# The order of ScalarE's work around the exponentials in the last attention layer's paired heads

**Profile.** How to read it: one execution, slowest core, us unless ns; L and a number is a source line. 1 busy time by engine, 2 the same in 40 slices (tenths; PEclk the granted TensorE clock), 3 DMA queues, 4 the chain that set the end, 5 groups by cost and what they waited for, 6 DMA issues and landing times.

```text
span 3011.0 us, 47914 instructions
## 1 busy us (share of the span) xinstructions
PE 2880.5 (96%) x16037; PEld 2414.1 (80%) x16037; DVE 1806.0 (60%) x3559; ACT 1114.3 (37%) x3622; POOL 1102.4 (37%) x914
## 2 busy tenths in 40 slices
PE   7999999999999998899999999999979999999999
PEld 6888888888887765677788888888767888778787
DVE  6544545444464369888666666667566565565644
ACT  4322222222242257722454444444332233333432
POOL 3433333433312257444232233332266444442221
PEclk9999999999999999999999999999999999999999
DMA  3111101111111111011111111110101111110111
GB/s 124 45 49 41 48 30 41 48 41 48 37 35 53 38 50 30 29 46 28 42 38 28 35 35 35 35 35 25 36 22 49 32 34 32 35 35 14 46 47 48
DMA packets 68519, 120.31 MB, mean 40 GB/s; under 512 B 8681, under 2 KB 14057, under 8 KB 68017
## 3 DMA queue, kind: packets, MB, share of 16 engines
q1 hardware_dynamic: 68402, 118.80, 13.3%
HBM read 116.61 MB, written 2.10 MB: 39 GB/s over the span
## 4 chain that ended last, share of the span: by engine, by line
PE 80%; DVE 10%; issue 4%; ACT 4%; POOL 2%; DVEq 0%; DMA 0%; SPq 0%; ACTq 0%; POOLq 0%
PE proj L485 34%; PE outp L485 23%; PE heado L1252 6%; PE score L1208 5%; PE proj L1112 4%; PE turn L1238 3%; PE score L485 2%; ACT tbuf L1410 1%; ACT acts L1459 1%; DVE acts L1597 1%; PE proj L501 1%; DVE x L1967 1%; PE proj L1175 1%; DVE blockmax L1982 1%; DVE picks L1992 0%
## 5 line engine op out<-in xcount | busy, mean ns | idle before, releaser
L485 PE MATMUL outp<-w_out,acts 128*128 128x512 f32 x3288 | 847.1, 401 | 14.6 <-DVE x L1967 5.3
L485 PEld LDWEIGHTS outp<-w_out,acts 128*128 128x128 f32 x3288 | 596.1, 189 | 147.5 <-DVE x L1967 14.3
L485 PE MATMUL proj<-xnT,w_in 128*128 128x512 f32 x2496 | 595.0, 394 | 0.9 <-ACT big L1320 0.9
L485 PEld LDWEIGHTS proj<-xnT,w_in 128*128 128x128 f32 x2496 | 464.9, 189 | 99.5 <-issue 3.6
L485 PE MATMUL proj<-ctxT,w_kv 128*128 128x512 f32 x1536 | 368.9, 396 | 24.2 <-POOL w_kv L866 23.2
L485 PEld LDWEIGHTS proj<-ctxT,w_kv 128*128 128x128 f32 x1536 | 287.6, 190 | 83.8 <-issue 18.8
L1591 DVE TENSOR_TENSOR x<-x,outp 128x512 f32<-128x512 f32 x360 | 244.2, 685 | 175.6 <-PE outp L485 172.4
L864 POOL TENSOR_TENSOR w_out<-ring,consts 128x512 fp32r<-128x512 f32 x96 | 105.6, 1100 | 656.1 <-PE outp L485 656.1
L1323 DVE COPY big<-proj 128x512 f32<-128x512 f32 x136 | 93.7, 689 | 344.8 <-PE proj L485 340.6
L864 POOL TENSOR_TENSOR w_kv<-ring,consts 128x512 fp32r<-128x512 f32 x93 | 100.2, 1077 | 465.4 <-DMA ring<-in_L_wk 445.3
L1320 ACT ACTIVATE big<-proj 128x512 f32<-128x512 f32 x136 | 81.4, 598 | 478.5 <-PE proj L485 471.9
(11 more groups left out here) (384 smaller groups left out, 4632.5 us busy)
## 6 DMA issues: line engine op xcount, KB each, us to landing
ring<-in_L_wq SPq DMA_DIRECT2D x96, 256.0 KB, 2.8
ring<-in_L_wo SPq DMA_DIRECT2D x96, 256.0 KB, 2.7
ring<-in_F_in SPq DMA_DIRECT2D x52, 256.0 KB, 2.7
ring<-in_L_wk SPq DMA_DIRECT2D x48, 256.0 KB, 2.7
ring<-in_L_wv SPq DMA_DIRECT2D x48, 256.0 KB, 3.3
ring<-in_F_out SPq DMA_DIRECT2D x41, 256.0 KB, 2.7
x<-in_x SPq DMA_DIRECT2D x2, 1024.0 KB, 8.5
big<-in_ctxT SPq DMA_DIRECT2D x4, 512.0 KB, 8.2
```

Source lines behind the costliest of these rows:

```text
L485: mm = pe.matmul(bank_ap, w_ap(a, c), rhs(b, c), start=first and c == 0 and n == 0, stop=last and c == chunks - 1 and n == len(PASSES) - 1)
```

**Starting point.**

| what | value |
|---|---|
| time, median of 3 runs | 3011.5 us (3010.38 to 3012.11) |
| the profiled execution | 3012.78 us, span 3011.0 us |
| TensorE busy, whole span | 2880.5 us (96%) |
| VectorE, ScalarE, GpSimd busy | 60%, 37%, 37% |
| 2250 to 2790 us (last attention layer): TensorE busy | 510.24 of 540 us |
| the same stretch: VectorE, ScalarE, GpSimd busy | 320.90, 163.16, 263.56 us |
| the same stretch: granted clock of TensorE | 0.99 |

**Computes.**

```python
def _L3_xattn_ref(query, kv, Wq, bq, Wkv, bkv, Wo, bo):
    scale = 1 / sqrt(HDIM)                       # NHEAD 32, NKV 8, G 4, HDIM 128
    q = (query @ Wq + bq).reshape(B, L, NKV, G, HDIM)
    k_, v_ = jnp.split(kv @ Wkv + bkv, 2, axis=-1)
    k, v = k_.reshape(B, Lk, NKV, HDIM), v_.reshape(B, Lk, NKV, HDIM)
    scores = jnp.einsum('blkgd,bmkd->bkglm', q, k) * scale
    attn = jax.nn.softmax(scores, axis=-1)
    o = jnp.einsum('bkglm,bmkd->blkgd', attn, v).reshape(B, L, NHEAD * HDIM)
    return o @ Wo + bo
...
x = x + _L3_xattn_ref(_layernorm(x), ctx_4096, L3_xattn_Wq, ...)
x = x + _L3_ffn_ref(_layernorm(x), ...)
```

**Modification.** In step 0 of a paired group, where the pair is the step's only projection, ScalarE copies the pair's block product before both halves of exponentials instead of between them. In step 1 of a paired group, which has no projection, each half's exponentials move from ahead of both evictions of `turn` to just behind that half's own eviction, ahead of the eviction of `heado`. No instruction is added or dropped, and no other engine's program changes.

```diff
+        def without(A, g, j):
+
+            return A.pairs(g) and j == 1
+
...
                 news = needed(A, g, j) if not early(g, j) else []
                 takes = [news[:1], [], news[1:]] if A.own_kv or A.normed else [[], news[:1], news[1:]]
+                if [new[2] for new in news] == ["pair"]:
+                    take_pair_act(act, A, *news[0][:2])
+                    takes = [[], [], []]
                 for new in takes[0]:
                     take_projection(act, True, A, *new)
-                for half in range(2 if not early(g, j) and not closing(A, g, j) else 0):
+                for half in range(2 if not early(g, j) and not closing(A, g, j) and not without(A, g, j) else 0):
                     if scored(g, j):
                         exps(*scored(g, j), half)
                     for new in takes[1 + half]:
...
                 for half in range(2):
                     u = 2 * (GH * g + j) + half
                     m.wait(act, "tfull", A.turn(g, j, f"T{half}") + 1)
                     act.activation(ptbuf[:, half, :], turn[:, :], ACT.Copy).then_inc(m["tfree"], 1)
...
+                    if without(A, g, j):
+                        exps(*scored(g, j), half)
                     if closing(A, g, j) and half == 1:
                         for ahead in range(2):
                             exps(*scored(g, j), ahead)
                     m.wait(act, "pv", u + 1)
                     act.activation(acts[:, j, 0, half * HALF:(half + 1) * HALF], heado[:, :], ACT.Copy)\
                        .then_inc(m["high"], 1)
```

**Effect.** Change in run time: -1.2%.

The changed kernel takes 2974.43 us (median of 4 runs, 2973.75 to 2975.13) against 3010.94 us (3007.09 to 3012.11): 36.5 us less, a ratio of 0.9881 with a 95% interval of 0.9864 to 0.9898.

The account below looks back on a forecast made before the run. The prediction took TensorE to bound the fourth attention layer; 3011.5 less 16.9 (second heads) and 7.2 (first heads) gave 2987.4, taken as 2988 us, range 2983 to 2998.

Parts of the forecast that it names:

- That TensorE bounds this layer and that both waits go whole: Fourth attention layer: TensorE busy 510.24 of 540 us; its waits for ScalarE in seven paired groups' first and second heads vanish.
- That the exponentials fit into ScalarE's gaps and nothing new is waited for: Second heads: moved exponentials run between evictions, in time for the next head's scores; no new wait of size.
- the feared outcome: Exponentials' second half late for the next head's scores: 4.6 us per group, 32.2 us more, about 3020 us; slower 0.03.
- The part kept back for waits on VectorE's additions: A little time may return as TensorE waits for VectorE's additions, so 2988 us was taken instead of 2987.4.
- The price of the two waits: Seven paired groups: 16.9 us saved at second heads' value products, 7.2 us at first heads' pair copies.
- What the wait does to the clock: TensorE's granted clock behind the waits: the prediction does not mention it and gives it no size.
- That the gains of the two reorderings add: The second heads' 16.9 us and the first heads' 7.2 us were both subtracted in full from 3011.5 us.

**Why the prediction was right in direction and too small.**

The main cause of the measured 36.5 us: twice in each of seven paired groups TensorE no longer stands still for ScalarE, and it no longer loses its clock over the longer of the two waits. Between starts of successive score products, the second heads of these groups take 64.5 us in sum instead of 89.5, and the first heads 147.5 instead of 156.7.

- **That TensorE bounds this layer and that both waits go whole: right.** The idle time ahead of the value products fell from 16.9 to 0.4 us, that ahead of the reused projection bank from 7.2 us to none.
- **That the exponentials fit into ScalarE's gaps and nothing new is waited for: right.** The scores that need them start right behind the second value product (2391.30 after 2390.41 in the group shown) with no idle time, so the feared outcome, scores that wait for late exponentials and a time of 3020 us, did not come. The part kept back for waits on VectorE's additions was not needed: 2.6 us against 2.5.
- **The price of the two waits: too small. This is the step that failed.** The prediction priced each wait at its row of idle time, 16.9 us for the second heads and 7.2 for the first, 24.1 in sum. The steps became shorter by 25.0 and 9.2 us, 34.2 in sum. Of this, 18.6 + 9.2 = 27.8 us are the waits at full clock, from start to start: 2.8 us for a wait whose row says 2.57, and 1.3 for one whose row says 1.03. An idle row counts from the modelled end of the last product, and products overlap: six of them start 0.25 us apart although one lasts some 0.40, so without a wait the next would have started 0.15 us before that end. And the first products behind a wait took about 0.1 us longer, eight value products 1.16 us instead of 1.05 at a clock of 1.00, six block products 1.67 instead of 1.55. By these rows a wait costs about 0.25 us more than its idle time, which is the difference found; no run tests it alone.
- **What the wait does to the clock: a term put at nothing, without a reason.** It is the other 6.4 us. Behind four of six waits of 2.57 us each, the granted clock fell to its lower level: in one group it was 1.00 during the wait, 0.71 in the 1.9 us behind it and 0.50 in the next 2.3 us, which of 2.4 GHz is 1.2. Six products took 2.67 us instead of 1.64 and the group 1.6 us more. That this is the clock was shown by keeping the wait and letting TensorE work through it: with 11 unneeded products there, the kernel before became 7.1 us faster (ratio 0.9981, 0.9972 to 0.9991), the clock stayed at 1.00, and all six groups took 12.1 us. The Trainium skill, "TensorE: Matmul & The Clock Gate", section "HAM oscillation — how this bites in real kernels", describes a kernel whose TensorE waits for data between groups of matmuls and starts each group at half clock. The trace agrees in part: the clock was 0.50 behind such a wait, but it fell behind four of the six and not behind each.
- **That the gains of the two reorderings add: right, within the intervals.** With the second head's reordering alone the kernel took 2986.79 us, 23.2 us less than before; with the first head's alone 2997.61 us, 12.4 us less. Of the 12.4 the first heads account for 9.3; the rest is not placed.

The two profiled executions differ by 37.7 us, 34.2 of them in these steps. The rest is not the change's. Behind the last scores of the layer 1.6 us are missing (224.8 us before, 223.2 after) and in the third heads 0.5 (159.9 and 159.4 in sum); but the kernel before with unneeded products in the wait, 11 or 20 of them, took 223.2 and 159.4 us as well, and there ScalarE keeps its old order. Ahead of the first head that the change touches lie 1.3 us (it starts at 2290.3 and 2289.0 us); with the same code ahead of it, it started between 2286.4 and 2290.5 us in the four other kernels profiled.

**What to carry to other kernels.**

Price a wait on the bounding engine from start to start, against the same place in a group that does not wait, and look at the granted clock behind it; here the idle row was a lower bound. On an engine that has slack and runs its work in the order of its program, put first what the bounding engine waits for next, even where the other work is older: here the eviction and the copy cost 0.6 us each, and the exponentials they overtook were needed microseconds later. Where such a wait cannot be removed, filling it with unneeded products may pay, if they end no later than it does: 11 in each of seven waits gained 7.1 us, 20 lost 6.9.

**What the runs showed of the hardware that was not expected.**

Equal waits have unequal prices. In the kernel before, with the same work ahead of it and 2.56 to 2.59 us of idle time each, the clock fell behind four waits and stayed at 1.00 behind two; with the first heads reordered and the second heads as before, it fell behind two of six. Behind the shorter waits of the kernel before, 1.47 us once and 1.0 us seven times, it stayed at 1.00. The runs do not show what decides.
